# One ScalarE copy of each tile's token indices in place of two GpSimd copies, in a mixture-of-experts stage

## The edit

Before, POOL copies a tile's index column twice: into `idx` for the gather and into `idx_add` for the add. Each copy has a semaphore of its own. After, ACT copies the column once into `idx`, and both DMAs read it. ACT makes the copy for tile t+3 between the high weights of tile t+3 and the scaling of tile t. Since slot (t+3) mod 4 of `idx` was last read by the add of tile t-1, the copy waits until that add has landed. The copies of the first three tiles are made ahead of the tile loop. The scratch columns of POOL's one-element operation (`tick`) that stands ahead of a DMA in the loop are spread over more columns.

```diff
-        tick_dve, tick_pool = sb("tick_dve", [P, 1]), sb("tick_pool", [P, 3])
+        tick_dve, tick_pool = sb("tick_dve", [P, 1]), sb("tick_pool", [P, 3 * UNROLL])
...
             idx = sb("idx", [P, UNROLL], U32, moe)
-            idx_add = sb("idx_add", [P, UNROLL], U32, moe)
...
-        idx_ok, idx_add_ok = sem("idx_ok"), sem("idx_add_ok")
+        idx_ok = sem("idx_ok")
...
             def gather(t, j):
 
                 wait(pool, x_ready, t - (UNROLL - 1))
-                nc.gpsimd.tensor_copy(idx[:, j:j + 1], tok_u[:, t:t + 1] if isinstance(t, int) else tok_u[:, bass.ds(t, 1)]
-                                      ).then_inc(idx_ok, 1)
                 pool.wait_ge(idx_ok, t + 1)
-                tick(1, t)
+                tick(UNROLL + j, t)
                 nc.gpsimd.indirect_dma_start(
                     out=xg[:, j, :], out_offset=None, in_=known(z_dram, t),
                     in_offset=bass.IndirectOffsetOnAxis(ap=idx[:, j:j + 1], axis=0)).then_inc(xg_ld[j], 16)
 
             def add(t, j):
-
-
-                nc.gpsimd.tensor_copy(idx_add[:, j:j + 1], tok_u[:, t:t + 1] if isinstance(t, int) else tok_u[:, bass.ds(t, 1)]
-                                      ).then_inc(idx_add_ok, 1)
-                pool.wait_ge(idx_add_ok, t + 1)
                 pool.wait_ge(yw_done, t + 1)
                 wait(pool, added, t * 16)
-                tick(2, t)
+                tick(2 * UNROLL + j, t)
                 nc.gpsimd.indirect_dma_start(
-                    out=known(acc, t), out_offset=bass.IndirectOffsetOnAxis(ap=idx_add[:, j:j + 1], axis=0),
+                    out=known(acc, t), out_offset=bass.IndirectOffsetOnAxis(ap=idx[:, j:j + 1], axis=0),
                     in_=yw[:, j, :], in_offset=None, compute_op=ALU.add).then_inc(added, 16)
...
+            def put_idx(t, j):
+
+                wait(act, added, t * 16 - 16 * (UNROLL - 1))
+                tok = tok_u[:, t:t + 1] if isinstance(t, int) else tok_u[:, bass.ds(t, 1)]
+                nc.scalar.copy(idx[:, j:j + 1], tok).then_inc(idx_ok, 1)
+
             act.wait_ge(tok_ok, 3)
+            for t in range(AHEAD):
+                put_idx(t, t)
             high_w(0, 0)
...
                 if left > AHEAD:
                     high_w(t + AHEAD, j + AHEAD)
+                    put_idx(t + AHEAD, (j + AHEAD) % UNROLL)
                 weigh(t, j % UNROLL)
```

## The program it belongs to

```python
x = x + tanh(g_xattn) * xattn(layernorm(x), ctx)          # 16 heads of 64
z = layernorm(x)                                          # 2048 tokens x 256
logits = z @ gate_w.T + gate_b                            # 8 experts
top_v, top_i = top_k(logits, 2)
h0 = z @ w0[e].T + b0[e];  h1 = z @ w1[e].T + b1[e]       # width 512
out_e = (h0 * silu(h1)) @ w2[e].T + b2[e]                 # back to 256
x = x + tanh(g_ffn) * sum over the two experts of softmax(top_v) * out_e
```

## Where the time went without the edit

| what | value |
|---|---|
| time of a launch, median of 3 runs | 954.95 us |
| lowest and highest of the 3 | 952.07 and 955.32 us |
| profiled execution: span from the first to the last instruction | 947.4 us |
| mean granted TensorE clock over the span | 0.976 |
| 640 to 782 us, unrolled expert tiles: busy PE, DVE, ACT, POOL | 110.71, 104.00, 69.57, 105.60 us of 142 |
| 782 to 912 us, loop of expert tiles: busy PE, DVE, ACT, POOL | 103.88, 92.72, 71.68, 113.52 us of 130 |
| granted clock in these two stretches | 0.93, 0.96 |
| waits of PE in the matmuls of the up products, 782 to 912 us | 26.1 us in 18 waits, put down to "issue" |

### One profiled run, no edit

How to read it: one execution, slowest core, us unless ns; L and a number is a source line. 1 busy time by engine, 2 the same in 40 slices (tenths; PEclk the granted TensorE clock), 3 DMA queues, 4 the chain that set the end, 5 groups by cost and what they waited for, 6 DMA issues and landing times.

```text
span 947.4 us, 14196 instructions
## 1 busy us (share of the span) xinstructions
PE 831.0 (88%) x4238; PEld 595.5 (63%) x4239; DVE 651.0 (69%) x1137; ACT 529.8 (56%) x1056; POOL 539.8 (57%) x441
## 2 busy tenths in 40 slices
PE   1699999999999899999999999997887687787884
PEld 1466666676666577666767766465665576666663
DVE  7686766866678666777665767737886477677672
ACT  3567676736567554657673566633554365555551
POOL 6254444434347443435642444833888888888883
PEclk9999999999999999999999999999998899999998
DMA  6310102101103101100100111776523222222221
GB/s 228 83 24 12 23 12 78 24 12 34 34 12 59 45 12 34 45 12 12 46 13 12 38 30 27 198 288 225 169 34 34 40 34 34 39 39 33 44 33 22
DMA packets 29231, 52.76 MB, mean 56 GB/s; under 512 B 5200, under 2 KB 19920, under 8 KB 28144
## 3 DMA queue, kind: packets, MB, share of 16 engines
q1 hardware_dynamic: 20528, 41.44, 14.5%
q0 software_dynamic: 8640, 10.53, 7.3%
HBM read 33.83 MB, written 9.73 MB: 46 GB/s over the span
## 4 chain that ended last, share of the span: by engine, by line
PE 66%; DVE 11%; issue 9%; POOL 6%; ACT 4%; DMA 2%; POOLq 1%; DVEq 0%; ACTq 0%; SPq 0%
PE proj L1191 13%; PE attn_out L1251 10%; PE scores L1191 9%; PE trans L1299 9%; PE scores L1269 7%; PE scores L1270 5%; PE attn_out L1390 5%; PE proj L1228 5%; DMA out_x<-yw,idx_add 2%; DVE k_lo L815 2%; POOL prob L506 1%; DVE z L805 1%; PE scores L1382 1%; DVE wu_lo L815 1%; POOL table_dram L518 1%
## 5 line engine op out<-in xcount | busy, mean ns | idle before, releaser
L506 POOL TENSOR_TENSOR prob<-prob,rsum 128x1024 f32<-128x1024 f32 x128 | 242.3, 1893 | 313.2 <-DVE rsum L1048 313.0
L698 ACT ACTIVATE prob<-scores,nmax 128x512 f32<-128x512 f32 x256 | 174.6, 692 | 29.1 <-DVE nmax L1051 29.0
L1051 DVE TENSOR_REDUCE nmax<-scores 128x2 f32<-128x1024 f32 x128 | 155.5, 1215 | 15.6 <-PE scores L1270 15.3
L1251 PE MATMUL attn_out<-probT,v_sb 128*64 128x512 f32 x512 | 138.0, 617 | 0.0
L1299 PE MATMUL trans<-ident,prob 128*128 128x128 f32 x1024 | 133.5, 273 | 3.1 <-POOL prob L506 1.9
L1299 PEld LDWEIGHTS trans<-ident,prob 128*128 128x128 f32 x1024 | 117.7, 141 | 20.7 <-ACT probT L690 4.0
L1269 PE MATMUL scores<-k_hi,q_st 128*128 128x512 f32 x256 | 115.0, 449 | 7.1 <-ACT prob L698 3.7
L1191 PE MATMUL scores<-wu_hi,xT_hi 128*128 128x512 f32 x156 | 73.7, 472 | 48.2 <-issue 40.9
L1061 DVE COPY probT<-trans 128x512 f32<-128x512 f32 x128 | 88.1, 688 | 33.1 <-PE trans L1299 31.2
L1269 PEld LDWEIGHTS scores<-k_hi,q_st 128*128 128x128 f32 x256 | 48.1, 188 | 93.2 <-issue 82.1
L1270 PE MATMUL scores<-k_lo,q_st 128*128 128x512 f32 x256 | 101.9, 398 | 0.0
(11 more groups left out here) (198 smaller groups left out, 1554.9 us busy)
## 6 DMA issues: line engine op xcount, KB each, us to landing
we<-in_w_exp SPq DMA_DIRECT2D x8, 1536.0 KB, 7.7
k_hi<-k_hi SPq DMA_DIRECT2D x64, 128.0 KB, 2.4
we<-in_b_exp SPq DMA_DIRECT2D x8, 640.0 KB, 9.2
z<-in_x SPq DMA_DIRECT2D x4, 512.0 KB, 4.7
ctx_raw<-in_ctxT SPq DMA_DIRECT2D x4, 512.0 KB, 4.3
prob<-in_w_kv SPq DMA_DIRECT2D x2, 1024.0 KB, 9.5
x_res<-in_x SPq DMA_DIRECT2D x4, 512.0 KB, 7.1
out_x<-x_res SPq DMA_DIRECT2D x4, 512.0 KB, 3.0
```

What stands on the lines that cost most here:

```text
L506: nc.gpsimd.tensor_tensor(pv, pv, rsum[:, r, :].unsqueeze(2).broadcast_to([P, 2, S]), ALU.mult).then_inc(p_ready, 1)
L698: e = nc.scalar.activation(prob[:, k % 2, h, 2 * half + j, :], sc[:, s % 2, j, :], ACT.Exp, bias=nmax[:, r, j:j + 1], scale=1.0, accum_out ...
L1051: nc.vector.tensor_reduce(nmax[:, r, :], sc[:, s % 2, :, :], axis=AX.X, op=ALU.max, negate=True).then_inc(max_done, 1)
L1251: last = nc.tensor.matmul(ops[hrows(h), :], v_sb[:, ring, kc, hrows(h)], probT[:, at, h, :], start=kc == 0, stop=kc == QC - 1)
```

## Timing with the edit

The kernel now needs 7.0% more time.

The change made the kernel slower: 1019.32 us (median of 4 runs, 1017.86 to 1021.03) against 954.10 us in the runs of the kernel before beside them. The ratio is 1.0697, 95% interval 1.0669 to 1.0724. That is 65 us more; 19 more were forecast, and the time lies outside the range of 956 to 998 us. The profiled execution took 1020.62 us, with a span of 1018.9 us; its granted TensorE clock was 0.944.

A forecast was written before the change was run, and what follows sets the result against it. The prediction took POOL to set the loop's pace, with a new closed chain of 8.1 us against 7.25: 17 us over 20 loop tiles plus 2 us for the unrolled ones, 19 more, giving 974 us, range 956 to 998 us.

The forecast's parts named there:

- POOL sets the pace: Loop: POOL's stream from one add to the next takes 7.25 us, nearly without a gap.
- one set of indices for both DMAs makes the gather of tile t+3 wait for the add of tile t-1: Loop: the gather waits for ACT's copy, which waits for that add to land, closing a chain of 8.1 us a period.
- ACT's own added work, one column per tile, has room: ACT, every tile: the prediction claimed the added copy of one column fits; it gave no time for it.
- A late copy of ACT's: Loop: ACT's copy comes so late anyway that the landed add doesn't bind; about 931 us, faster by over 0.5% 0.11.
- 2 us had been allowed: The 19 unrolled tiles: same chain, in part hidden where POOL issues other DMAs between add and next gather; 2 us allowed.
- chain through the landed add: Loop: add landing, ACT's copy, gather, low weights and next add form one closed period, 8.1 us against 7.25.
- 17 us had been forecast for the loop: Loss over the 20 loop tiles, at 0.85 us each.
- 4.62 us had been counted: Loop, add to gather: 3.9 us landing, 0.3 us ACT's copy with handoffs, 0.42 us from copy's end to gather.
- a period under 6 us: Loop: taking POOL's two copies, 0.77 and 1.58 us, out of its stream would alone bring the period this low.
- The way to the other side: Loop: landed add doesn't bind, POOL saves about 1.2 us on each of 20 tiles; about 931 us; faster by over 0.5% 0.11.

## Afterwards

### Why the prediction had the right direction and the wrong size

The main cause is that the change hung POOL's gather on two things that themselves come after POOL's own work of a tile before: on an add that must have landed, and on ACT's high weights, which stand ahead of the copy in ACT's order. Each closes a chain from tile to tile. With the first alone (one copy, made by POOL) the kernel took 993.84 us, with the second alone (ACT's copy at the same place, without the wait for an add) 994.31 us, with both 1019.32 us, and with ACT's copies and neither chain 932.22 us, against 954.10 us before (953.0 us beside the three experiments). Each of the two losses of 41 us is what is left after the copies that POOL no longer makes; against the kernel with ACT's copies and neither chain, the second chain alone costs 62 us and both together 87 us. The two don't add up, since POOL waits for whichever of the two comes last. The wider scratch columns of the one-element operations aren't the cause: the kernel that took 932.22 us has them too.

Point by point:

- That POOL sets the pace, and that one set of indices for both DMAs makes the gather of tile t+3 wait for the add of tile t-1, was right. With this chain alone POOL waited 71.7 us in 31 copies for an add to land. It explains most of the loop: 9.04 us a tile with this chain alone, 9.33 with both chains, 7.13 before.
- The first step that failed is "ACT's own added work, one column per tile, has room". The work is small, 0.19 us a copy; its place was not looked at. A late copy of ACT's was named only as a way to the faster time, as the landed add would then not bind; that a late copy holds POOL up by itself was missed. ACT makes the copy behind the high weights of the same tile, those come behind the high part of x of the tile before, that comes behind TensorE's transposes and second up product, and that product waits for POOL's low weights. So the copy that lets POOL go on stands behind POOL's own last result. In the 16 unrolled tiles, for which 2 us had been allowed together with the last 3, this is the chain that sets the time: 9.46 us a period with this chain alone, 9.63 with the change, 8.37 with the chain through the landed add alone, 7.94 before. Those 16 periods cost 27 us. Moving the copy to the head of ACT's tile, ahead of that work, and nothing else, brought the kernel from 994.31 to 932.22 us.
- The second step that failed is the size of a term. The chain through the landed add was put at 8.1 us a loop tile, 0.85 us over before, and measured 9.04 us with that chain alone, 1.9 us over before. With both chains the 19 loop periods cost 41.9 us, where 17 us had been forecast for the loop. Most of what was missing lies between the add and the gather. There 4.62 us had been counted: 3.9 us for the add to land, 0.3 us for the copy with its handoffs, an estimate, and 0.42 us from the copy's end to the gather. In the 19 loop periods of the kernel with one copy by POOL it took 5.32 us in the mean, 4.17 to the copy and 1.15 from its start to the gather. The landing itself was about right, 3.8 us in the median there. From the gather to the low weights it took 1.25 us instead of 1.05, the low weights 1.69 instead of 1.54, and from their end to the add 0.77 us where 0.89 had been counted.
- Behind this size stands a misread row. POOL's old second copy, behind the low weights, has a row of 1.58 us, and it was counted as a cost that goes away with the copy, down to a period under 6 us if nothing else held POOL up. It takes 0.2 us elsewhere; the rest is a wait, and it stayed in other rows of POOL. With ACT's copies and neither chain the period is 6.58 us. In the changed kernel the one-element operation behind the low weights takes 1.59 us at 864.49, with 866.23 - 864.53 = 1.70 us from the end of the low weights to the add; it is 1.7 us in 11 of the 19 loop periods and 0.31 in the other 8. In most of those a row ahead of it is longer, the one-element operation ahead of the gather (1.61 us at 870.40) or the low weights themselves (2.39 us at 844.06). How much of the 0.94 us that were missing is this wait was not isolated.

What POOL waits for behind its low weights can be read from VectorE's own part of the low weights, which runs at that time. These rows are of the timeline, of the kernel before and then of the changed one (VectorE, POOL):

```profile
828.67 2.97 DVE L815 TENSOR_TENSOR wu_lo<-we,wu_hi 128x1408 fp32r<-128x1408 f32 x1
830.10 1.59 POOL L578 COPY idx_add<-tok_u 128x1 uint32 x1
838.44 1.65 DVE L815 TENSOR_TENSOR wu_lo<-we,wu_hi 128x1408 fp32r<-128x1408 f32 x1
837.37 0.19 POOL L578 COPY idx_add<-tok_u 128x1 uint32 x1
```

```profile
863.14 2.88 DVE L816 TENSOR_TENSOR wu_lo<-we,wu_hi 128x1408 fp32r<-128x1408 f32 x1
864.49 1.59 POOL L512 TENSOR_TENSOR tick_pool<-mhalf 128x1 f32<-128x1 f32 x1
870.35 1.61 DVE L816 TENSOR_TENSOR wu_lo<-we,wu_hi 128x1408 fp32r<-128x1408 f32 x1
874.68 0.20 POOL L512 TENSOR_TENSOR tick_pool<-mhalf 128x1 f32<-128x1 f32 x1
```

POOL's small operation ends with VectorE's large one to within 0.06 us (831.64 and 831.69, 866.02 and 866.08), whichever small operation it is, and takes 0.2 us where VectorE doesn't run its part. VectorE's part is itself 1.3 us longer where it starts while POOL makes its own low weights (2.88 at 863.14 against 1.61 at 870.35). So the two engines take turns, and the last in line carries the time in its row. The Trainium skill states such a rule on the page "SBUF — State Buffer", section "Who interferes with whom": a VectorE instruction with two inputs in SBUF and a GpSimd instruction that reads SBUF exclude each other, and the later one blocks until the first is done. These rows agree with it.

- The way to the other side was a kernel in which the landed add doesn't bind: POOL saves about 1.2 us on each of 20 loop tiles and the time is about 931 us. With ACT's copies, the gather's made early and no wait for an add, the kernel took 932.22 us, but that the numbers are so close is luck: a loop tile saves 0.55 us, 6.58 against 7.13, still with a one-element operation of 1.58 us in most, and the rest comes from the unrolled periods, 7.54 us against 7.94, and from a first add that starts 2.7 us earlier.

What stays open: in the changed kernel TensorE's clock falls more often than before, 0.87 granted between 819 and 996 us against 0.95 in the loop before. In the loop it was 0.85 with the chain through the landed add alone and 0.92 with the one through ACT's order alone. A slow second up product is part of the chain through ACT's order, so some of the loss comes by way of the clock. How much was not isolated. Nor was it separated, inside ACT's order, how much is due to the copy's standing behind the second up product and how much to its standing behind the landing of the gather before it; moving the copy opened both.

### What to carry to other kernels

When a small operation moves to another engine, ask what stands ahead of it in that engine's order, and follow that work back: if it leads to the engine that will wait for the result, a copy of 0.19 us closes a chain over whole tiles. When two users share one buffer slot, the slot is free only after the later user is done, here an add that lands 3.9 us after its issue; count that chain as well. And before the time of a small operation is booked as saved, look at what ends together with it: a row of 1.59 us for an operation that elsewhere takes 0.19 is a wait, and it can stay in another row of the same engine.

### What the runs showed of the hardware

TensorE's granted clock fell to one half, 1.2 of 2.4 GHz, in second up products that came after long idle stretches. The changed kernel, by stretch (us of the stretch, then busy time of PE, PEld, DVE, ACT and POOL with instruction counts, granted clock, DMA share, GB/s):

```profile
836.80:838.40 1.60, 1.59 (x8) 1.29 (x9) 1.40 (x1) 0.00 (x0) 1.44 (x1) 1.00 0.00 0
...
846.55:849.45 2.90, 2.90 (x7) 2.21 (x8) 0.00 (x0) 0.00 (x0) 1.67 (x2) 0.50 0.21 17
864.60:866.20 1.60, 1.56 (x7) 1.29 (x8) 1.43 (x1) 0.00 (x0) 1.47 (x1) 1.00 0.00 0
874.83:877.70 2.87, 2.87 (x7) 2.18 (x8) 0.00 (x0) 0.00 (x0) 1.67 (x2) 0.50 0.22 11
```

After idle stretches of 1.48 and 1.81 us the product took 1.6 us at the full clock; after 4.36 and 4.80 us it took 2.9 us at half the clock. In the changed kernel the two chains thus work on each other. The copy at 842.42 us had waited 0.99 us for the landed add; the product behind it was the slow one at 846.55, and the next copy came at 852.53, behind the high weights, after POOL had waited 4.42 us for it. In the kernel with ACT's copies, the gather's made early and no wait for an add, the granted clock was 1.00 from 780 to 905 us.
